# Chunk 0 of a feed-forward and attention block: every engine gets its own order of work, and the first up piece is decoded ahead of the normalisation

**Trace summary.** The page is one execution under the profiler, slowest core; times in us unless marked ns, Lnnn a source line. Parts: engine busy times, 40 slices in busy tenths (PEclk is TensorE's granted clock), DMA queues, the critical chain, the costliest instruction groups (busy, mean ns, idle before and its releaser), DMA issues.

```text
span 913.7 us, 15657 instructions
## 1 busy us (share of the span) xinstructions
PE 898.9 (98%) x6259; PEld 400.8 (44%) x6259; DVE 626.6 (69%) x935; ACT 473.8 (52%) x640; POOL 297.0 (33%) x510
## 2 busy tenths in 40 slices
PE   7999999999999999999999999999999999999998
PEld 5556555544544444323545322235442222355445
DVE  7995345757889889778987877787967671353221
ACT  3562342143247332687442688873269989831340
POOL 4777452134135430132641011143301101433340
PEclk9999999999999999999999999999999999999999
DMA  8000032024000060000003300000000000000000
GB/s 284 1 1 1 1 80 37 1 64 54 1 2 1 1 116 2 1 1 2 1 1 76 64 2 1 2 1 1 1 25 1 1 1 2 1 1 1 24 1 23
DMA packets 19816, 20.20 MB, mean 22 GB/s; under 512 B 3104, under 2 KB 18464, under 8 KB 19744
## 3 DMA queue, kind: packets, MB, share of 16 engines
q1 hardware_dynamic: 18096, 17.77, 8.8%
q10 hardware_dynamic: 1648, 1.44, 0.5%
HBM read 12.78 MB, written 6.29 MB: 21 GB/s over the span
## 4 chain that ended last, share of the span: by engine, by line
PE 93%; DVE 3%; ACT 2%; issue 1%; DMA 0%; POOL 0%; ACTq 0%; DVEq 0%; POOLq 0%
PE ps L1057 13%; PE ps L1248 13%; PE ps L1074 13%; PE ps L1058 12%; PE ps L1059 12%; PE ps L1208 8%; PE ps L1232 8%; PE ps L1075 6%; ACT inter L673 2%; PE ps L1044 1%; PE ps L1179 1%; PE ps L1220 1%; PE ps L1171 1%; DVE oT L768 1%; PE ps L1159 1%
## 5 line engine op out<-in xcount | busy, mean ns | idle before, releaser
L992 DVE TENSOR_REDUCE sg<-ps 128x2 f32<-128x1024 f32 (+3 forms) x320 | 329.7, 1061 | 74.2 <-PE ps L1208 49.1
L673 ACT ACTIVATE inter<-ps 128x1024 f32<-128x1024 f32 (+3 forms) x320 | 266.5, 909 | 107.5 <-PE ps L1232 105.1
L547 POOL TENSOR_TENSOR inter<-wreg,inter 128x512 f16<-128x512 f32 x112 | 130.2, 1167 | 202.6 <-ACT inter L652 202.6
L557 POOL TENSOR_SCALAR_AFFINE_SELECT inter<-inter 128x128 f32<-128x128 f32 x256 | 67.1, 293 | 324.0 <-ACT inter L673 323.9
L1074 PE MATMUL ps<-wd,inter 128*128 128x512 f16 x512 | 170.2, 380 | 0.0
L689 ACT ACTIVATE wreg<-ps,gelu_in 128x512 f32<-128x512 f32 x100 | 68.6, 686 | 193.9 <-PE ps L1059 193.7
L1248 PE MATMUL ps<-inter,v 128*17 128x512 f32 (+3 forms) x1280 | 145.0, 533 | 0.3 <-DVE oT L602 0.3
L860 DVE SCALAR_TENSOR_TENSOR wreg<-ps,kappa,wreg 128x512 f32<-128x512 f32 x116 | 86.5, 746 | 84.6 <-PE ps L1059 80.9
L1075 PE MATMUL ps<-wd,inter 128*128 128x256 f16 x512 | 139.6, 273 | 0.0
L1232 PE MATMUL ps<-qreg,kreg 50*128 50x512 f16 (+3 forms) x640 | 103.9, 350 | 1.8 <-ACT inter L673 1.0
L1208 PE MATMUL ps<-kreg,qreg 48*128 48x512 f16 (+3 forms) x640 | 101.5, 349 | 1.0 <-DVE sg L992 0.4
(11 more groups left out here) (136 smaller groups left out, 844.5 us busy)
## 6 DMA issues: line engine op xcount, KB each, us to landing
qk_split<-oT SPq DMA_DIRECT2D x4, 1024.0 KB, 4.1
kreg<-qk_split SPq DMA_DIRECT2D x24, 128.0 KB, 4.5
qreg<-qk_split SPq DMA_DIRECT2D x24, 128.0 KB, 6.7
xres<-in_L_attn_x SPq DMA_DIRECT2D x3, 512.0 KB, 8.8
out_x<-xres SPq DMA_DIRECT2D x3, 512.0 KB, 3.0
kreg<-in_L_ffn_gate_W_packed SPq DMA_DIRECT2D x4, 256.0 KB, 5.7
kreg<-in_L_ffn_up_W_packed ACTq DMA_DIRECT2D x4, 256.0 KB, 7.1
kreg<-in_L_ffn_down_W_packed SPq DMA_DIRECT2D x1, 1024.0 KB, 9.7
```

Of the source, the lines that this page charges most:

```text
L547: pool.tensor_tensor(inter[:, 1, u, :], prod_ring[:, u % 3, :], inter[:, 0, u, :], ALU.subtract).then_inc(s_inter, 1)
L673: act.activation(p_slot(pair)[:, :, 0:w // EDGE, :], ps[:, 512 * b:512 * b + 1024].rearrange("p (a k q) -> p a k q", a=2, q=EDGE)[:, :, 0: ...
L992: dve.tensor_reduce(m_part[:, r, part, col:col + 9:8], both[:, :, 0:width], AX.X, ALU.max).then_inc(s_slot_read, 1)
```

**Old kernel.**

- median of 3 runs: 915.35 us (915.29 to 915.77)
- the profiled execution's own time: 915.39 us
- span of the profiled execution: 913.7 us
- TensorE matmul busy: 898.9 us, 98%
- VectorE busy: 626.6 us, 69%
- ScalarE busy: 473.8 us, 52%
- GpSimd busy: 297.0 us, 33%
- share of TensorE in the chain that ended last: 93%
- granted TensorE clock: 1.0

**Task.**

```python
def ffn(x):                       # x: 2048 x 256
    Wg, Wu = dequant(gate), dequant(up)      # 2048 x 256 each, 4-bit codes times scales
    Wd = dequant(down)                       # 256 x 2048
    inter = gelu_tanh(x @ Wg.T) * (x @ Wu.T)
    return inter @ Wd.T

x = x + 0.5 * ffn(layernorm(x))
x = x + attention(layernorm(x))   # 16 heads of 16, causal, softmax
x = x + 0.5 * ffn(layernorm(x))
```

**Modification.** The common list is gone. Each engine gets a string of letters and does what each letter says, in order; the n-th of a letter is its n-th piece, group or tile. On TensorE `i` is a transpose of the identity whose result nobody reads, `w` transposes a group, `x` transposes a tile of x, `g` and `u` are the gate and up tiles, `r` and `e` pass the largest values to all partitions. On ScalarE `w` and `x` are the high halves, `g` the gelu and `h` the high half of the product. On VectorE `d` decodes a piece, `l` is a low half of weights, `X` a low half of x, `p` a product, `S` and `s` statistics, `Y` a normalised tile; `x`, `R` and `O` handle the largest values of the projections, `A` and `P` those of the feed-forward weights, and `G`, `K` and `T` are small scalars. On GpSimd `d` multiplies by the scales, `r` is the power of the variance, `l` a low half of the product and `n` a normalisation. Every letter keeps the waits that its step had. The second `d` of VectorE stands ahead of `YYYY`, and two `w` more stand ahead of the first `g` on TensorE.

```diff
         W_BANKS = 3
         PV_BANK, DOWN_BANKS = 4, 4
 
-        GROUP_AT = (0, 1, 1, 1, 3, 3, 6, 6, 12, 12, 12, 14, 16, 16, 18, 20, 22, 26, 26, 27, 28, 29, 29, 31, 31, 31)
-        DECODE_AT = (0, 0, 1, 3, 6, 11, 13, 15, 20, 24)
-        OTHER_AT = ((16, "widest", 0), (24, "widest rows", 2), (26, "statistics", 0), (27, "widest everywhere", 2),
-                    (28, "powers", 2), (29, "statistics", 1), (30, "statistics", 2), (30, "statistics", 3),
-                    (31, "normalise", 1))
-
-        first = []
-        products = [("gate", 0), ("gate", 1)]
-        for n in range(NT):
-            products += [("up", n)] + ([("gate", n + 2)] if n + 2 < NT else [])
-        for i, product in enumerate(products):
-            first.append(product)
-            first += [("decode", 2 + p) for p, k in enumerate(DECODE_AT) if k == i]
-            first += [("weights", 2 + p) for p, k in enumerate(GROUP_AT) if k == i]
-            first += [(kind, n) for k, kind, n in OTHER_AT if k == i]
+        FIRST = {
+            "tensor": ("iiiiiiiiiiiiriiiiiiiieiiiiiiiiwwiiiiiiiixxxxiiiiiiiiwwgguwugwgwuggwugwuuwwuwrggugegwuwwu"
+                       "gwwugwuugwwguwwuwwgwwuww"),
+            "scalar": "wxxwwwghggwwwhgghwwhwghgwgghwwgwhhgwwhhggwwghwhgwwwwhwhwwwhghw",
+            "vector": "dSSSASGPKdYYYYlXXdllldpxdlpldplplsdpldlplRdplplsdplpdllspslTpOldlplllplllpllpl",
+            "gpsimd": "drdddldldllddldllllddldlllllln",
+        }
+
+        def first_letters(engine):
+
+            nth = {letter: itertools.count() for letter in FIRST[engine]}
+            return [(letter, next(nth[letter])) for letter in FIRST[engine]]
 
         steps = [(NG * c + g, c, g, j) for c in range(NCH) for g in range(NG) for j in range(TPC * (c + 1))]
...
-            for kind, n in first:
-                if kind == "decode":
+            for letter, n in first_letters("gpsimd"):
+                if letter == "d":
                     decoded(n)
-                elif kind == "up":
+                elif letter == "r":
+                    pool.wait_ge(s_var, 1)
+                    pool.tensor_tensor(rstd[:, :], rstd[:, :], minus_half[:, :], ALU.pow).then_inc(s_rstd, 1)
+                elif letter == "l":
                     pool.wait_ge(s_ihigh, n + 1)
                     pool.tensor_tensor(inter[:, 1, n, :], prod_ring[:, n % 3, :], inter[:, 0, n, :],
                                        ALU.subtract).then_inc(s_inter, 1)
-                elif kind == "normalise":
-                    normalise(pool, own, n, JOBS[n][0])
...
-                    if kind == "gate":
-                        act.wait_ge(s_gate, n + 1)
-                        act.wait_ge(s_prod, 1 if n < 3 else n - 1)
-                        act.activation(gelu_ring[:, n % 3, :], bank(n % 2), ACT.Gelu_apprx_tanh,
-                                       scale=gelu_in[:, 0:1]).then_inc(s_gelu, 1)
-                        if n >= 2:
-                            high(0, n - 2)
-                    elif kind == "weights":
-                        weights_high(n)
-                high(0, NT - 2)
-                high(0, NT - 1)
-                act.wait_ge(s_xt, 2)
-                x_high_half(0)
-                x_high_half(1)
-
...
-            weights_high(0)
-            act.wait_ge(s_xt_first, 1)
+            for letter, n in first_letters("scalar"):
+                if letter == "w":
+                    weights_high(n)
+                elif letter == "x":
+                    act.wait_ge(s_xt if n else s_xt_first, 1)
+                    x_high_half(n)
+                elif letter == "g":
+                    act.wait_ge(s_gate, n + 1)
+                    act.wait_ge(s_prod, 1 if n < 3 else n - 1)
+                    act.activation(gelu_ring[:, n % 3, :], bank(n % 2), ACT.Gelu_apprx_tanh,
+                                   scale=gelu_in[:, 0:1]).then_inc(s_gelu, 1)
+                elif letter == "h":
+                    high(0, n)
+            act.wait_ge(s_xt, 2)
             x_high_half(0)
-            act.wait_ge(s_xt, 1)
             x_high_half(1)
-            weights_high(1)
-            first_chunk()
...
@@ -771,9 +763,6 @@
                     step[0] += 1
                     dve.wait_ge(s_dve, step[0])
                     c = code_pair[n % 2][k]
-                    if n == 0 and k == 1:
-                        dve.wait_ge(s_const, 1)
-                        amax_on_diagonal(1, 3)
                     last = dve.tensor_scalar(c, c, -0x72000000, None, ALU.bitwise_and)
                 last.then_inc(s_code, 1)
...
 
-            decode(0)
-            dve.wait_ge(s_x[0], 16)
-            for n in range(TPC):
-                if n == 2:
-                    dve.wait_ge(s_x_back, 16)
-                statistics(0, n)
-            step[0] += TPC
-            dve.wait_ge(s_dve, step[0])
-            aggregate()
-            dve.wait_ge(s_stats, 1)
-            dve.tensor_scalar(rstd[:, :], mv[:, :, 1], EPS, 2.0 ** (-2 * X_POW), ALU.add, ALU.mult).then_inc(s_var, 1)
-            own(dve.tensor_scalar(neg_mean[:, :], mv[:, :, 0], -1.0, None, ALU.mult))
-            powers(1, slice(0, 3), W_POW + FP4_POW)
-            dve.sem_inc(s_scaled, 1)
-            dve.wait_ge(s_rstd, 1)
-            for n in range(TPC):
-                dve.tensor_scalar(yn[:, n, :], xres[:, D * n:D * n + D], neg_mean[:, n:n + 1],
-                                  rstd[:, n:n + 1], ALU.add, ALU.mult).then_inc(s_yn_first if n < TPC - 1 else s_yn, 1)
-
-            dve.tensor_scalar(kappa[:, :], pow_i[:, 0:1], 2.0 ** (I_POW - X_POW - W_POW), None, ALU.mult)
-            dve.tensor_scalar(gelu_in[:, :], pow_r[:, 0:1], 2.0 ** (-X_POW - W_POW), None, ALU.mult)
-
             def x_low_half(half):
                 t = slice(HALF * half, HALF * half + HALF)
                 last = dve.tensor_tensor(xT[0][:, 1, :, t], XT_BANKS[half], xT[0][:, 0, :, t], ALU.subtract)
-                if half:
-                    last.then_inc(s_xl, 1)
-
-            weights_low(0)
-            dve.wait_ge(s_xh_first, 1)
-            x_low_half(0)
-            dve.wait_ge(s_xh, 1)
-            x_low_half(1)
-            decode(1)
-            weights_low(1)
-            own(dve.tensor_scalar(tmp1[:, :], pow_r[:, 0:1], pow_r[:, 1:2], 0.5 * 2.0 ** (-I_POW - W_POW),
-                                  ALU.mult, ALU.mult))
-            own(dve.tensor_scalar(s_down[:, :], tmp1[:, :], pow_r[:, 2:3], None, ALU.mult))
+                last.then_inc(s_xl if half else s_xl_first, 1)
 
...
             def first_chunk():
-                for kind, n in first:
-                    if kind == "up":
+                for letter, n in first_letters("vector"):
+                    if letter == "d":
+                        decode(n)
+                    elif letter == "S":
+                        tile = (n + 2) % TPC
+                        if n == 0:
+                            dve.wait_ge(s_x_back, 16)
+                        elif n == 2:
+                            dve.wait_ge(s_x[0], 16)
+                        statistics(0, tile)
+                    elif letter == "G":
+                        dve.wait_ge(s_dve, step[0])
+                        aggregate()
+                        dve.wait_ge(s_stats, 1)
+                        dve.tensor_scalar(rstd[:, :], mv[:, :, 1], EPS, 2.0 ** (-2 * X_POW), ALU.add,
+                                          ALU.mult).then_inc(s_var, 1)
+                        own(dve.tensor_scalar(neg_mean[:, :], mv[:, :, 0], -1.0, None, ALU.mult))
+                    elif letter == "Y":
+                        dve.wait_ge(s_rstd, 1)
+                        dve.tensor_scalar(yn[:, n, :], xres[:, D * n:D * n + D], neg_mean[:, n:n + 1],
+                                          rstd[:, n:n + 1], ALU.add, ALU.mult).then_inc(s_yn_first if n < TPC - 1 else s_yn, 1)
+                    elif letter == "A":
+                        dve.wait_ge(s_const, 1)
+                        amax_on_diagonal(1, 3)
+                    elif letter == "P":
+                        powers(1, slice(0, 3), W_POW + FP4_POW)
+                        dve.sem_inc(s_scaled, 1)
+                    elif letter == "K":
+                        dve.tensor_scalar(kappa[:, :], pow_i[:, 0:1], 2.0 ** (I_POW - X_POW - W_POW), None, ALU.mult)
+                        dve.tensor_scalar(gelu_in[:, :], pow_r[:, 0:1], 2.0 ** (-X_POW - W_POW), None, ALU.mult)
+                    elif letter == "T":
+                        own(dve.tensor_scalar(tmp1[:, :], pow_r[:, 0:1], pow_r[:, 1:2], 0.5 * 2.0 ** (-I_POW - W_POW),
+                                              ALU.mult, ALU.mult))
+                        own(dve.tensor_scalar(s_down[:, :], tmp1[:, :], pow_r[:, 2:3], None, ALU.mult))
+                    elif letter == "X":
+                        dve.wait_ge(s_xh if n else s_xh_first, 1)
+                        x_low_half(n)
+                    elif letter == "l":
+                        weights_low(n)
```

(118 more changed lines are left out.)

**Forecast.** TensorE bounds the span, sharing chunk 0 with VectorE; VectorE's last low half, 72.66 us less 0.65 less 1.05 plus 1.4, ends at 72.4 us, so down begins 1.6 us earlier: 913.7 us, range 911.8 to 915.2 us.

**Effect.** The kernel needs nearly the same time, 0.34% less.

The changed kernel took 912.10 us (912.08 to 912.33, 7 runs), the kernel before 915.29 us (914.76 to 915.77, 7 runs, taken in two lots). The ratio is 0.9966 with a 95% interval of 0.9956 to 0.9977: 3.2 us less, and by the interval at least 2.1 us less.

What follows compares the result with a forecast made beforehand.

Steps and rivals of the forecast that it cites:

- Where the gain is made: TensorE before its first down product at 74.40 us: whatever it gains or loses there should reach the end.
- The start: Chunk 0's start: first gate product some 0.7 us later plus 0.9 us for two transposes, first up product 4 us earlier.
- 0.7 us of decode that isn't hidden: First up piece's decode, ahead of the normalisation: costs about 1.34 us, half hidden behind waits for ScalarE.
- 0.9 us of transposes: TensorE at the start: two transposes ahead of the first gate product delay it by 0.9 us.
- The first up tile was forecast at 19.2 us: First up product near 19.2 us in place of 23.35 us, a lead that does not survive whole.
- What bounds chunk 0: Down waits for VectorE's low half of the last group, ending at 72.4 us; down begins about 72.8 us, 1.6 us earlier.
- a way to lose 3 us: Strongest way to slower: ten decodes meet GpSimd's multiplication longer, 0.3 us each, giving 916.8 us; slower by over 0.2%: 0.10.
- The 2.22 us: A decode's first two passes on VectorE: 0.67 us alone, 2.22 us beside GpSimd's multiplication.
- The late stall on the projections' maxima: Late TensorE stall in chunk 0: it also goes, but within the same limit set by VectorE.

**Why the forecast fell short by half.**

The main cause of the 3.2 us is two things together. The first up tile begins 2.62 us earlier (20.73 for 23.35 us), and behind it the new order lets TensorE run almost without a pause until down: its pauses there add up to 0.2 us in place of 1.7 us, so that it needs 50.24 us in place of 50.88 us although the transposes of two weight groups more, about 0.9 us, now lie in this stretch. 2.62 and 0.64 us are the 3.26 us by which down begins earlier. The lead counts only with the new order: with a first up tile nearly as early (21.02 us) and the old order behind it the kernel took 915.35 us, as against 915.40 us before (TensorE's pauses were 3.3 us there, 1.2 us of them made by that kernel's own two decodes in a row). And the new order makes a late first up tile count in full: with one exchange on VectorE that made it 1.8 us later the kernel took 913.96 us, 1.9 us more. With the decode and the two groups put back behind the normalisation, and the rest of the new order kept, it took 914.84 us; some of this rise comes from a ScalarE order that no longer fitted.

- Where the gain is made: the prediction said that what TensorE gains ahead of its first down product reaches the end. Right: 3.26 us at that point, 3.2 us in the time.
- The start: it had the first gate tile 1.6 us later (0.7 us of decode that isn't hidden, 0.9 us of transposes). Measured 3.8 us. Two terms were put at nothing. The moved decode sets off GpSimd's multiplication, which ran beside the four normalised tiles, and these took 2.86 us in place of 1.38 us: 1.5 us. And the rest of the new start wasn't counted: in it a 3x3 instruction for the largest values stands beside GpSimd's first multiplication and took 1.06 us in place of 0.15 us, and VectorE reached the place of the normalisation 0.6 us later even without the decode. With the decode and the two groups put back alone, the first gate tile still began at 16.28 us and not at 14.37 us, as 16 more identity transposes and that late instruction then held TensorE up. The first up tile was forecast at 19.2 us and came at 20.73 us: a lead of 2.6 us in place of 4 us. Which side of the next decode the up piece's low halves stand on was worth 1.8 us of that lead, and 1.9 us of time.
- What bounds chunk 0: the prediction took VectorE's work as the same, had down wait for VectorE's low half of the first projection group, put the end of that at 72.4 us and down at 72.8 us. This is the step that failed. That low half ended near 69.9 us (it began at 69.21 us), and TensorE did not wait for it: with no pause in its own work it began down at 70.97 us. TensorE, not VectorE, was the bound. VectorE's work was the same in instructions, not in time: the prediction named the lengthening of decode passes beside GpSimd only as a way to lose 3 us, and the ten decodes went the other way by 9.1 us (26.9 to 17.8 us). Its busy time over the whole span fell by 4.6 us only, as other instructions, the normalised tiles among them, took longer. The 2.22 us that the prediction read as a decode beside GpSimd's multiplication stood beside GpSimd's low halves of the product; the wait is the same. For the old order the bound by VectorE fits: a first up tile 2.3 us earlier brought nothing there.
- The late stall on the projections' maxima was said to be worth nothing by itself. Right: with only that step moved the kernel before took 915.54 us, and TensorE paused 0.8 us four microseconds later, for GpSimd's last multiplication.
- The time: 913.7 us forecast, 912.1 us measured, inside 911.8 to 915.2 us; 1.6 us of gain was forecast and 3.2 us came. That the time lies inside the range is partly luck. Had the first up tile come at 19.2 us as forecast, the same 50.24 us behind it would have put down at 69.4 us and the time near 910.5 us, an estimate from these numbers and below the range.

That the passes wait for GpSimd was tried: with twenty further multiplications on GpSimd, 23.1 us, the ten decodes took 33.6 us, and instructions of VectorE with an operand in PSUM stayed at 0.74 us. The Trainium skill has this as a rule, in "SBUF — State Buffer", section "Who interferes with whom": a VectorE instruction in a two-port mode and a GpSimd instruction take the shared ports in turn, for the whole instruction, and one with at most one input in SBUF outside those modes is left alone. The traces agree with both halves, by means of 0.85 and 0.91 us for 0.41 us and by 0.74 us unchanged.

What stays open is how much of the 9.1 us TensorE needed. It was not all: VectorE rests 2.6 us in 46 us of the new order, and with the one exchange the decodes took 19.6 us, 1.8 us more, while TensorE still ran from first up to down in 50.4 us. No kernel had the old order with short passes, so it isn't shown whether TensorE's pauses went because the passes are shorter or because the order itself brings each product and group sooner.

**What to carry to other kernels.**

Before a step is moved on one engine, look at what it releases on the other and what stands beside that: here the moved decode itself cost 1.34 us and what it set off on GpSimd 1.5 us more. An engine that looks busy without a gap may be waiting inside its instructions: compare the mean of a form with its shortest case (0.83 us and 0.41 us for the decode's first pass in the kernel before) before taking its work as a fixed bound. Here a lead at the start was kept only where the stage behind it ran at the leading engine's pace, so try the lead and the stage behind it apart and together.

**What the runs showed of the hardware.**

- A VectorE instruction on three partitions and three columns took 1.06 us in place of 0.15 us beside a GpSimd multiplication: the wait goes by GpSimd's instruction (1.06 us for one 128x512 f32), not by the size of VectorE's. In a kernel with the same start whose 3x3 instruction began later, at 8.39 us, it took 0.47 us and ended, like GpSimd's multiplication, at 8.86 us.

```profile
7.81 1.06 DVE L773 TENSOR_TENSOR amax_diag<-ident,amax_top 3x3 f32<-3x3 f32 x1
```

- TensorE stood for 2.15 us until that step was done, and in the stretch from 10 to 14 us its granted clock was 0.65 in the mean, from 10 to 12 us 0.50, which is the level of 1.2 GHz. In the kernel with the up piece's low halves behind the next decode, whose start has the same order, TensorE stood for 1.5 us, the clock there was 1.00 (2.4 GHz), and the first gate matmul came at 18.23 us against 18.14 us: TensorE's clock did not set that start. Nor is it in the time: executions of the changed kernel with a mean clock of 0.998 and of 1.000 took 912.08 and 912.10 us. The changed kernel, then the other:

```profile
10.00:14.00 4.00, 4.00 (x25) 3.94 (x24) 3.75 (x13) 0.69 (x1) 2.44 (x3) 0.65 1.03 401
```

```profile
10.00:14.00 4.00, 4.00 (x26) 4.00 (x25) 3.74 (x13) 0.69 (x1) 2.45 (x3) 1.00 1.04 406
```
